# Ln and Exp for the division in both WKV layers, a weight column in the expert rows, accumulating gathers and another order in the last stage

## The chip, the cores and the metric

The kernel is one program on 1 core of one Trainium2 chip. Its time is the device time of one execution in microseconds (us). Five engines with an instruction stream each take part: PE (TensorE, matmuls and transposes), DVE (VectorE), ACT (ScalarE, activation functions), POOL (GpSimd) and SP (which here only issues DMAs). They wait for each other by counting semaphores. PSUM holds matmul results, SBUF everything else.

## The reference

Two layers of a network on x, 4 batches of T = 512 tokens with C = 512 channels, fp32. Cut to what is computed:

```python
def _bi_wkv(r, k, v, w, u, time_emb):              # r = x, k = v = fside
    tf = sigmoid(sum(time_emb, axis=-1))[:, None, None]
    decay = exp(-exp(w))[None, :] * (0.5 + 0.5 * tf[:, :, 0])
    ek = exp(minimum(k, 30.0)); ekv = ek * v
    # forward and backward recurrences  a = a * decay + ekv,  b = b * decay + ek
    euk = exp(minimum(u[None, None, :] + k, 30.0))
    num = nf + nb - ekv + euk * v
    den = df + db - ek + euk
    return sigmoid(r) * (num / maximum(den, 1e-08)) * (0.8 + 0.2 * tf)

def layer0_ffn(t):                                  # 16 experts, inner 352, top 2, shared inner 704
    weights, indices = top_k(softmax(t @ gate_w.T), 2)
    y = sum over experts of swiglu(t, w1[e], w3[e], w2[e]) * w_e
    return y + swiglu(t, sw1, sw3, sw2)             # swiglu: (silu(t @ wa.T) * (t @ wb.T)) @ wo.T

def layer1_ffn(x):                                  # inner 2048
    h = silu(bitlinear158(x, w1, b1))               # rms norm, int8 rows, ternary weights
    h = gelu(h, approximate=False)
    h = layer_norm(h, ln_g, ln_b)
    return bitlinear158(h, w2, b2)

x = x + layer0_ffn(_bi_wkv(x, fside, fside, L0 w, u, cond))
x = x + layer1_ffn(_bi_wkv(x, fside, fside, L1 w, u, cond))
```

## The kernel before

The program is written by hand, engine by engine, in three blocks that follow each other with a barrier; the order on each engine is the order of the code.

**Block m** (to about 372 us) makes layer 0's WKV, the gate and the shared expert. A unit u is one chunk of 128 channels (c = u % 4) of one batch (b = u // 4), a tile of 128 x 512; there are 16. All engines run a loop over b and c. On DVE iteration u clips k for unit u+2 (prep_dve), then mixes unit u+1 (mix_dve: four scans, two sums, max times gate, reciprocal L262, the product into mixed L266), then works on the hidden tiles of the shared expert of batch b-1 (hidden, L518 and L522; two tiles in each of the iterations c = 0, 1, 2). ACT's iteration: the high part of mixed (x_hi), copies of turned rows into tok, the exponentials of unit u+2 (prep_act; 1 + exp(-x) in place of the sigmoid), then in batch 0 the high parts of the shared weights (pieces), in batch 1 sums of |w| of layer 1, then tanh and high parts of the hidden tiles, and with c = 3 the evictions of the down products (evict). POOL makes the low parts and the products ev, uv (prep_pool) and issues the scatters of rows to xslots. SP loads x_in of unit u once mixed of unit u-2 is there, both being double-buffered. Every fp32r product is made of a high and a low part.

**Block e** (to about 822 us) runs 47 blocks of 128 rows through the experts: load rows_in from xslots, turn, up products, silu, down products, store to yslots. Three blocks (part 0, 1, 2) carry one unit of layer 1's WKV, 16 units: DVE clips, scans, sums, divides (reciprocal, ratio) and rounds one piece of the last FFN's weights; ACT makes the exponentials, the ternary copy of a piece (ternary), the gate's tanh (L917) and the parts of the rows. With the last block of a unit ACT waits for `rounded` ahead of that tanh. New expert weights, in 16 of the 47 blocks, are split into high and low parts by ACT and POOL (L844, L848).

**Block f** (to the end) is the last FFN, with 16 tiles t of 128 tokens. DVE's step: pre (L1358), z of tile t+4 (L1318), out (L1368), pre2 (L1374), combine of tile t+5 (L1310: x + both expert rows times their weights), beta, hid (L1385), amax (L1388), hq (L1395). ACT: tanh (L1259), Square, Gelu (L1267), negmu, Square, the quantised rows and the copies of turned rows from PSUM. POOL gathers the two expert rows of tile t+7 into ya and yb, and takes the small powers. LEAD = 5 is the tiles by which combine runs ahead, RING = 4 the buffers of z.

## Time and profile before

| | us |
|---|---|
| median of 3 runs | 1119.1 (1116.66 to 1121.54) |
| the profiled execution | 1120.05 |
| its span | 1118.3 |
| DVE busy | 917.1 (82%) |
| PE busy | 799.5 (71%) |
| ACT busy | 525.4 (47%) |
| POOL busy | 452.7 (40%) |

A busy share is a mean over the three blocks, which have different limits. In each of them the engines work in a loop in which one waits for another; the timeline of an engine shows the loop's length and where it stands idle. In square brackets behind an idle time is the engine and line that ended it. TensorE's clock was granted at 0.893 of full speed on average.

### The profile page before, as it was taken

Reading aid. Unit: us, or ns where it says so; the run is one execution under the profiler, and the core shown is the slowest. Engines: PE = TensorE matmul, PEld = TensorE weight load, DVE = VectorE, ACT = ScalarE, POOL = GpSimd, SP = SyncE. Lnnn points to the kernel's source line nnn. Section 1 sums busy time; section 2 is a strip of 40 time slices with the busy share of each in tenths; the row PEclk is TensorE's granted clock in tenths of the full one; section 3 lists DMA queues with packets and bytes.
Section 4 is the critical chain, followed back from the end, with each engine's and each line's share of the span. In section 5 each row is a group of like instructions: output and inputs, shape, how many; then the busy total and the mean of one; then the engine's idle time right before and its main releaser. Section 6 shows DMA issues by size and latency. Waiting matters only on the chain. (4 is left out here: it accounts for less than half of the span.)

```text
span 1118.3 us, 15391 instructions
## 1 busy us (share of the span) xinstructions
PE 799.5 (71%) x3948; PEld 610.0 (55%) x3949; DVE 917.1 (82%) x971; ACT 525.4 (47%) x858; POOL 452.7 (40%) x352
## 2 busy tenths in 40 slices
PE   1018859778999589949849769889834667678765
PEld 1017637557676477849749658778722333333332
DVE  6999994986831189989989979999926999999885
ACT  3335533323211344543534525454314888888884
POOL 3863313413257442453271554464044444552210
PEclk9999879889999899978969869999956799998998
DMA  3327662320034835544553555564157344431111
GB/s 119 99 78 240 231 216 76 132 85 1 20 123 170 281 118 173 192 130 165 185 157 134 176 169 166 169 211 157 39 191 185 74 97 103 104 91 42 38 38 38
DMA packets 66217, 145.81 MB, mean 130 GB/s; under 512 B 7731, under 2 KB 7731, under 8 KB 65907
## 3 DMA queue, kind: packets, MB, share of 16 engines
q1 hardware_dynamic: 56438, 120.02, 32.2%
q0 software_dynamic: 9728, 25.17, 8.8%
q8 instruction: 24, 0.39, 0.1%
q14 instruction: 27, 0.22, 0.1%
HBM read 103.75 MB, written 41.42 MB: 130 GB/s over the span
## 5 line engine op out<-in xcount | busy, mean ns | idle before, releaser
L1081 PE MATMUL ps<-wuh,ah 128*128 x376 | 138.1, 367 | 68.6 <-POOL wul L844 65.0
L844 POOL TENSOR_TENSOR wul<-rawu,wuh 128x704 f32 (+1 forms) x64 | 117.1, 1859 | 124.0 <-ACT wuh L887 124.0
L1081 PE MATMUL ps<-wul,ah 128*128 x376 | 131.2, 349 | 0.0
L1081 PE MATMUL ps<-wuh,al 128*128 x376 | 131.0, 348 | 0.0
L1081 PEld LDWEIGHTS ps<-wuh,ah 128*128 128x128 f32 x376 | 79.5, 211 | 78.8 <-issue 78.6
L848 POOL TENSOR_TENSOR wdl<-rawd,wdh 128x512 f32 (+3 forms) x48 | 68.5, 1454 | 95.1 <-ACT wdh L895 95.1
L1411 PE MATMUL ps_i<-wq,xqT 128*128 128x512 bf16 x256 | 76.1, 464 | 35.8 <-DVE pre L1358 34.7
L917 ACT ACTIVATE gatev<-ps 128x352 f32<-128x352 f32 x47 | 21.6, 460 | 130.5 <-DVE piece L1008 59.3
L1081 PEld LDWEIGHTS ps<-wul,ah 128*128 128x128 f32 x376 | 79.6, 212 | 0.1
L648 PE MATMUL ps_u<-xh,s13h 128*128 128x512 f32 (+1 forms) x192 | 79.6, 415 | 0.0
L1081 PEld LDWEIGHTS ps<-wuh,al 128*128 128x128 f32 x376 | 79.4, 211 | 0.0
L648 PE MATMUL ps_u<-xl,s13h 128*128 128x512 f32 (+1 forms) x192 | 78.1, 407 | 0.0
L648 PE MATMUL ps_u<-xh,s13l 128*128 128x512 f32 (+1 forms) x192 | 77.9, 406 | 0.0
L628 PE MATMUL ps_t<-ident,mixed 128*128 128x128 f32 x64 | 13.5, 347 | 85.9 <-DVE mixed L266 85.9
L392 POOL TENSOR_TENSOR hl<-hf,hh 128x512 fp32r<-128x512 f32 (+1 forms) x24 | 32.7, 1366 | 96.5 <-ACT hh L467 96.4
L887 ACT ACTIVATE wuh<-rawu 128x704 f32 (+1 forms) x64 | 48.4, 787 | 49.2 <-DMA rawu<-w 48.2
L1411 PEld LDWEIGHTS ps_i<-wq,xqT 128*128 128x128 bf16 x256 | 28.3, 115 | 78.7 <-issue 61.4
L1454 PE MATMUL ps_z<-wq,hqT 128*128 128x512 bf16 x256 | 61.4, 395 | 13.5 <-ACT hqT L1248 13.5
L1094 PE MATMUL ps_o<-wdh,bh 128*128 x141 | 60.9, 432 | 4.8 <-DVE bl L957 4.7
L518 DVE SCALAR_TENSOR_TENSOR th<-th,ps_u 128x512 f32<-128x512 f32 (+1 forms) x24 | 16.4, 683 | 57.5 <-ACT th L460 57.5
L661 PE MATMUL ps_y<-s2h,hh 128*128 128x512 f32 x96 | 43.9, 457 | 27.1 <-ACT y_sb L473 26.5
L1222 POOL TENSOR_TENSOR rstd<-msv,half 128x1 f32<-128x1 f32 x16 | 13.9, 870 | 111.1 <-ACT msv L1273 111.1
(214 smaller groups left out, 2400.6 us busy)
## 6 DMA issues: line engine op xcount, KB each, us to landing
rawu<-w SPq DMA_DIRECT2D x64, 352.0 KB, 4.1
rows_in<-xslots SPq DMA_DIRECT2D x47, 256.0 KB, 3.5
yslots<-y_sb SPq DMA_DIRECT2D x47, 256.0 KB, 2.4
xslots<-zero SPq DMA_DIRECT2D x9, 1280.0 KB, 6.9
k_in<-kT SPq DMA_DIRECT2D x32, 256.0 KB, 3.0
raw<-wp SPq DMA_DIRECT2D x16, 512.0 KB, 4.7
rawd<-w SPq DMA_DIRECT2D x32, 256.0 KB, 4.4
piece<-wp SPq DMA_DIRECT2D x16, 512.0 KB, 5.2
```

The lines of the kernel that those rows point to most:

```text
L392: pool.tensor_tensor(hl[0:r, f], hf[0:r, f % 2], f32(hh[0:r, f]), ALU.subtract).then_inc(s["h_lo"], 1)
L518: dve.scalar_tensor_tensor(out=th[0:r, f % 2], in0=th[0:r, f % 2], scalar=1.0, in1=ps_u[0:r, f % 2, 0], op0=ALU.add, op1=ALU.mult).then_in ...
L648: last = pe.matmul(ps_u[0:r, f % 2, w], l_, r_[:, b % 2, c], start=(c == 0 and i == 0), stop=(c == CK - 1 and i == 2))
L661: last = pe.matmul(ps_y[:], l_, r_, start=(f == 0 and i == 0), stop=(f == SFT - 1 and i == 2))
L844: pool.tensor_tensor(buffer(wul, n, j), rawu[:, j], f32(buffer(wuh, n, j)), ALU.subtract).then_inc(s["pool_lo"], 1)
L848: pool.tensor_tensor(buffer(wdl, n, j)[0:r], rawd[0:r, j], f32(buffer(wdh, n, j)[0:r]), ALU.subtract).then_inc(s["pool_lo"], 1)
L887: act.activation(buffer(wuh, n, j), rawu[:, j], ACT.Copy).then_inc(s["wu_hi"], 1)
L917: act.activation(gatev[:], ps_1[:, p, 0:F], ACT.Tanh, scale=0.5).then_inc(s["tanh"], 1)
L1081: last = pe.matmul(ps[:, p, 0:F], l_[:, p, c], r_, start=(c == 0 and k == 0), stop=(c == CK - 1 and k == 2))
L1094: last = pe.matmul(ps_o[:], l_[0:r, p, f], r_, start=(f == 0 and k == 0), stop=(f == FT - 1 and k == 2))
L1411: pe.matmul(ps_i[:, n * C:(n + 1) * C], xqT[:, t % 2, c], w1q[:, 2 * c + n // 2, (n % 2) * C:(n % 2 + 1) * C], start=c == 0, stop=False)
L1454: last = pe.matmul(ps_z[:], hqT[:, k], w2q[:, k // 2, (k % 2) * C:(k % 2 + 1) * C], start=k == 0, stop=k == IK - 1)
```

## The change

Block m: the sigmoid is made as 0.5 (1 + tanh(x/2)), with the half in a factor of the batch (half_out). 1/den is exp(-ln(den)) on ACT (invert_act), refined by one Newton step in divide_dve. On DVE iteration u is now: scans of unit u+2, division of unit u+1, clips of u+3, sums of u+2, hidden tiles. On ACT the preparation is that of u+3, and the inversion of u+2 stands behind it, ahead of pieces, sums and tanh. fw has two buffers. The rows that go to the experts have 513 columns, the last holding half the token's weight for that expert; all rows of k = 0 are scattered ahead of those of k = 1.

Block e: rows_in has the column too; ACT copies it (weigh) and the hidden product takes it as its factor in place of 0.5, so yslots holds rows that are weighted already. The division is like that of m: invert(u-1) on ACT in part 0, the three operations of finish on DVE in the same part. The ternary copy moves from part 2 to part 0, and the gate's tanh no longer waits for `rounded`. The WKV operations of a unit are spread differently over the three parts. POOL adds x to yshared by four accumulating DMAs of 1 MB.

Block f: combine is gone; the gathers accumulate into x1, the row of k = 0 first, that of k = 1 four steps later. The base rows are loaded in five groups. DVE's step is: pre(t), quantise(t-1), inverse, out(t-3), pre2(t), z(t+4), hid(t), stats; the down product is that of t-2, one step later, with two buffers of hqT. ACT's tanh of tile t+1 comes at the end of step t. Small operations go from ACT and DVE to POOL.

The diff, cut to its core:

```diff
-                dve.tensor_scalar(ofac[:], tf[:], 0.2, 0.8, ALU.mult, ALU.add).then_inc(s["tf"], 1)
+                dve.tensor_scalar(ofac[:], tf[:], -0.2, -0.8, ALU.mult, ALU.add).then_inc(s["tf"], 1)
+                dve.tensor_scalar(half_out, tf[:], -0.1, -0.4, ALU.mult, ALU.add).then_inc(s["tf"], 1)
...
             def prep_act(act, u):
                 p = u % 2
-                act.wait_ge(s["k_clipped"], u + 1)
+                act.wait_ge(s[f"x_in{p}"], landed(u))
+                act.activation(x_in[:, p], x_in[:, p], ACT.Tanh, scale=0.5).then_inc(s["gate"], 1)
+                act.wait_ge(s["clipped"], 2 * u + 1)
                 act.activation(ev[:, p, 1], ev[:, p, 1], ACT.Exp).then_inc(s["ek_ready"], 1)
-                act.wait_ge(s["uk_clipped"], u + 1)
+                act.wait_ge(s["clipped"], 2 * u + 2)
                 act.activation(uv[:, p, 1], uv[:, p, 1], ACT.Exp).then_inc(s["eu_ready"], 1)
-                act.wait_ge(s[f"x_in{p}"], landed(u))
-                act.activation(x_in[:, p], x_in[:, p], ACT.Exp, scale=-1.0).then_inc(s["ex"], 1)
-                act.wait_ge(s["ex"], 2 * u + 1)
-                act.activation(x_in[:, p], x_in[:, p], ACT.Copy, bias=1.0).then_inc(s["ex"], 1)
+            def invert_act(act, u):
+                p = u % 2
+                act.wait_ge(s["step"], 3 * u + 3)
+                act.activation(ev[:, p, 1], fw[:, p, 1], ACT.Ln).then_inc(s["inv"], 1)
+                act.wait_ge(s["inv"], 2 * u + 1)
+                act.activation(ev[:, p, 1], ev[:, p, 1], ACT.Exp, scale=-1.0).then_inc(s["inv"], 1)
...
+            def divide_dve(dve, u):
+                b, p = u // CK, u % 2
+                dve.wait_ge(s["inv"], 2 * u + 2)
+                dve.tensor_tensor(uv[:, p, 1], fw[:, p, 1], ev[:, p, 1], ALU.mult).then_inc(s["newton"], 1)
+                dve.scalar_tensor_tensor(out=fw[:, p, 0], in0=fw[:, p, 0], scalar=half_out[:, b:b + 1], in1=ev[:, p, 1],
+                                         op0=ALU.mult, op1=ALU.mult).then_inc(s["newton"], 1)
+                dve.wait_ge(s["newton"], 3 * u + 2)
+                dve.scalar_tensor_tensor(out=fw[:, p, 0], in0=uv[:, p, 1], scalar=-2.0, in1=fw[:, p, 0],
+                                         op0=ALU.add, op1=ALU.mult).then_inc(s["newton"], 1)
+                dve.wait_ge(s["gate"], u + 1)
                 wait(dve, s["mixed_read"], u - 1)
                 wait(dve, s["x_lo"], u - 1)
-                dve.scalar_tensor_tensor(out=mixed[:, p], in0=fw[:, 0], scalar=unit_out[:, b, c:c + 1], in1=fw[:, 1],
-                                         op0=ALU.mult, op1=ALU.mult).then_inc(s["mixed_ready"], 1)
+                dve.wait_ge(s["newton"], 3 * u + 3)
+                dve.scalar_tensor_tensor(out=mixed[:, p], in0=x_in[:, p], scalar=1.0, in1=fw[:, p, 0],
+                                         op0=ALU.add, op1=ALU.mult).then_inc(s["mixed_ready"], 1)
...
                     if n in (3, 7, 11):
-                        load(sp, n // 4 + 2)
+                        load(sp, n // 4 + 3)
...
                 prep_act(act, 1)
+                invert_act(act, 0)
+                prep_act(act, 2)
+                invert_act(act, 1)
                 for b in range(B + 1):
                     for c in range(CK):
                         if b == 2 and c == 0:
                             act.wait_ge(s["abs_summed"], NW)
                         if b < B:
                             x_hi(b, c)
+                        if CK * b + c + 3 < NUNIT:
+                            prep_act(act, CK * b + c + 3)
                         if CK * b + c + 2 < NUNIT:
-                            prep_act(act, CK * b + c + 2)
+                            invert_act(act, CK * b + c + 2)
...
                         u = CK * b + c
                         if u + 2 < NUNIT:
-                            prep_dve(dve, u + 2)
+                            scan_dve(dve, u + 2)
                         if u + 1 < NUNIT:
-                            mix_dve(dve, u + 1)
+                            divide_dve(dve, u + 1)
+                        if u + 3 < NUNIT:
+                            prep_dve(dve, u + 3)
+                        if u + 2 < NUNIT:
+                            sum_dve(dve, u + 2)
...
+                def add_x(b):
+                    wait(pool, s["x_added"], 16 * b)
+                    pool.dma_start(yshared[TT * b:TT * (b + 1)].rearrange("t p c -> p t c"),
+                                   x[TT * b:TT * (b + 1)].rearrange("t p c -> p t c"), accum_op=ALU.add).then_inc(s["x_added"], 16)
...
                         a_hi(i + 1, 1 - p, not is_first(i))
+                        weigh(i + 1, (part + 1) % NROWS)
                         with act.If(changed > 0):
                             split_up(i + 1, n)
-                    if part == PER - 1:
-                        act.wait_ge(s["rounded"], u + 1)
+                    if part == 0 and not is_first(u):
+                        invert(u - 1)
...
+                def invert(u):
+                    act.wait_ge(s["step"], 9 * u + 7)
+                    act.activation(bw[:, 0], fw[:, 1], ACT.Ln).then_inc(s["inv"], 1)
+                    act.wait_ge(s["inv"], 2 * u + 1)
+                    act.activation(bw[:, 0], bw[:, 0], ACT.Exp, scale=-1.0).then_inc(s["inv"], 1)
                 def ternary(m, p):
+                    act.wait_ge(s["rounded"], m + 1)
...
                 def finish(u):
-                    dve.wait_ge(s["step"], STEPS * u + 8)
-                    dve.scalar_tensor_tensor(out=ratio[:, ds(u)].rearrange("p a t -> p (a t)"), in0=fw[:, 0],
-                                             scalar=out1[:, ds(u)], in1=fw[:, 1],
-                                             op0=ALU.mult, op1=ALU.mult).then_inc(s["ratio"], 1)
+                    dve.wait_ge(s["inv"], 2 * u + 2)
+                    dve.tensor_tensor(bw[:, 1], fw[:, 1], bw[:, 0], ALU.mult).then_inc(s["step"], 1)
+                    dve.scalar_tensor_tensor(out=fw[:, 0], in0=fw[:, 0], scalar=out1[:, ds(u)], in1=bw[:, 0],
+                                             op0=ALU.mult, op1=ALU.mult).then_inc(s["step"], 1)
+                    dve.wait_ge(s["step"], STEPS * u + 9)
+                    dve.scalar_tensor_tensor(out=ratio[:, ds(u)].rearrange("p a t -> p (a t)"), in0=bw[:, 1],
+                                             scalar=-2.0, in1=fw[:, 0],
+                                             op0=ALU.add, op1=ALU.mult).then_inc(s["ratio"], 1)
...
+                def gather(t, k):
+                    for n, (a, _) in enumerate(loads):
+                        if t == a and k == 0:
+                            pool.wait_ge(s[f"base_in{n}"], 16)
+                    if k:
+                        pool.wait_ge(s[f"gathered0{t % RING}"], 16 * (t // RING + 1))
+                    wait(pool, s[f"gathered{k}{t % RING}"], 16 * (t // RING))
+                    pool.indirect_dma_start(x1[:, t], None, yslots, bass.IndirectOffsetOnAxis(
+                        ap=slot[:, k, t:t + 1], axis=0), compute_op=ALU.add).then_inc(s[f"gathered{k}{t % RING}"], 16)
...
+                    if there(t + 1):
+                        q = (t + 1) % 2
+                        act.wait_ge(s["up_done"], t + 2)
+                        wait(act, s["hq"], t)
+                        wait(act, s["sq"], t)
+                        act.activation(hid5[:, q], ps_i[:], ACT.Tanh, scale=col(halfalpha, t + 1)).then_inc(s["tanh"], 1)
...
+                def quantise(t):
+                    dve.wait_ge(s["normed"], t + 1)
+                    dve.tensor_reduce(col(amax2, t), hid5[:, t % 2], AX_X, ALU.max, apply_absolute_value=True).then_inc(s["tail"], 1)
+                    dve.wait_ge(s["tail"], 3 * t + 1)
+                    dve.tensor_scalar(col(m2, t), col(amax2, t), 1.0 / 127.0, TINY / 127.0, ALU.mult, ALU.max).then_inc(s["tail"], 1)
+                    dve.wait_ge(s["tail"], 3 * t + 2)
+                    dve.reciprocal(col(quant2, t), col(m2, t)).then_inc(s["tail"], 1)
+                    dve.wait_ge(s["tail"], 3 * t + 3)
+                    wait(dve, s["h_turned"], 2 * t)
+                    dve.tensor_scalar(hq[:], hid5[:, t % 2], col(quant2, t), ROUND16, ALU.mult, ALU.add).then_inc(s["hq"], 1)
```

In the order of ACT's instructions for block m, in an iteration with two hidden tiles (batch 2), stood before: xh is the high part of mixed, tok the copy of turned rows, ev and uv the exponentials, x_in the gate, th and hh the shared expert's tanh and high part.

```order
L448 ACTIVATE xh<-mixed 128x512
L452 ACTIVATE tok<-ps_t 128x4x128
L221 ACTIVATE ev<-ev 128x512
L223 ACTIVATE uv<-uv 128x512
L225 ACTIVATE x_in<-x_in 128x512
L227 ACTIVATE x_in<-x_in 128x512
L460 ACTIVATE th<-ps_u 128x512 x2
L467 ACTIVATE hh<-hf 128x512 x2
```

Now the same iteration of ACT has the gate first, and the inversion ev<-fw, ev<-ev:

```order
L480 ACTIVATE xh<-mixed 128x512
L484 ACTIVATE tok<-ps_t 128x4x128
L228 ACTIVATE x_in<-x_in 128x512
L230 ACTIVATE ev<-ev 128x512
L232 ACTIVATE uv<-uv 128x512
L238 ACT_TABLE_LOAD
L238 ACTIVATE ev<-fw 128x512
L240 ACT_TABLE_LOAD
L240 ACTIVATE ev<-ev 128x512
L492 ACTIVATE th<-ps_u 128x512 x2
L499 ACTIVATE hh<-hf 128x512 x2
```

Between the exponentials and the tanh of the hidden tiles there are now four instructions, two of them table loads.

On DVE the iteration of block m was, from the clips to the hidden tiles (fw and bw the scans' results, each row of the scans standing for a pair; the order prints them as SCALAR_TENSOR_TENSOR):

```order
L214 TENSOR_SCALAR ev<-k_in 128x512
L215 TENSOR_SCALAR uv<-k_in,wu_sb 128x512
L244 SCALAR_TENSOR_TENSOR fw<-ps_d,ev 128x512 x2
L247 SCALAR_TENSOR_TENSOR bw<-ps_d,ev 128x512 x2
L251 SCALAR_TENSOR_TENSOR fw<-bw,decay,fw 128x2x511
L255 TENSOR_TENSOR fw<-fw,uv 128x1024
L259 SCALAR_TENSOR_TENSOR fw<-fw,x_in 128x512
L262 RECIPROCAL fw<-fw 128x512
L266 SCALAR_TENSOR_TENSOR mixed<-fw,unit_out 128x512
L518 SCALAR_TENSOR_TENSOR th<-th,ps_u 128x512
L522 SCALAR_TENSOR_TENSOR hf<-th,ps_u 128x512
```

Now the iteration begins with the scans of unit u+2, and the four operations of the division of unit u+1 (L278 to L288) stand ahead of the clips:

```order
L256 SCALAR_TENSOR_TENSOR fw<-ps_d,ev 128x512 x2
L259 SCALAR_TENSOR_TENSOR bw<-ps_d,ev 128x512 x2
L278 TENSOR_TENSOR uv<-fw,ev 128x512
L279 SCALAR_TENSOR_TENSOR fw<-fw,weight,ev 128x512
L282 SCALAR_TENSOR_TENSOR fw<-uv,fw 128x512
L288 SCALAR_TENSOR_TENSOR mixed<-x_in,fw 128x512
L221 TENSOR_SCALAR ev<-k_in 128x512
L222 TENSOR_SCALAR uv<-k_in,wu_sb 128x512
L266 SCALAR_TENSOR_TENSOR fw<-bw,decay,fw 128x2x511
L270 TENSOR_TENSOR fw<-fw,uv 128x1024
L272 TENSOR_SCALAR fw<-fw 128x512
L555 SCALAR_TENSOR_TENSOR th<-th,ps_u 128x512
```

The reciprocal L262 is gone, and the sums of a unit stand ahead of the hidden tiles, its division behind the next unit's scans.

On ACT in a step of block f, before, starting with the tanh of tile t (L1259); L1280 and L1288 are the sum of squares and the quantised row of z, L1292 the sigmoid for z, L1298 and L1299 the turned rows for the next up product:

```order
L1259 ACTIVATE hid_9947<-ps_i,halfalpha 128x2048
L1262 ACTIVATE junk,hsum<-hid_9947 128x2048
L1264 ACTIVATE ms_9985<-hsum 128x1
L1267 ACTIVATE hid_9947,gsum<-pre,halfalpha 128x2048
L1269 ACTIVATE negmu<-gsum 128x1
L1271 ACTIVATE junk,vsum<-hid_9947,negmu 128x2048
L1273 ACTIVATE msv<-vsum 128x1
L1248 ACTIVATE hqT<-ps_k 128x1024
L1280 ACTIVATE junk_9967,ssq<-z_9954 128x512
L1288 ACTIVATE xq<-z_9954,quant_9973 128x512
L1292 ACTIVATE sig<-x_9946 128x512
L1248 ACTIVATE hqT<-ps_k 128x1024
```

Now the step starts with Gelu (L1347), and the tanh of the next tile is L1374:

```order
L1347 ACTIVATE hid_10660,gsum<-pre,halfalpha 128x2048
L1349 ACTIVATE negmu<-gsum 128x1
L1351 ACTIVATE junk,vsum<-hid_10660,negmu 128x2048
L1353 ACTIVATE msv<-vsum 128x1
L1358 ACTIVATE junk_10678,ssq<-z_10665 128x512
L1362 ACTIVATE xq<-z_10665,quant_10684 128x512
L1338 ACTIVATE hqT<-ps_k 128x1024
L1368 ACTIVATE sig<-x_10659 128x512
L1374 ACTIVATE hid_10660<-ps_i,halfalpha 128x2048
L1378 ACTIVATE xqT<-ps_m 128x512
L1379 ACTIVATE arow<-ps_m 128x128
L1338 ACTIVATE hqT<-ps_k 128x1024
```

The tanh moved from the head of a step to behind the quantised row and the sigmoid of later tiles, and half of the turn (L1338) behind it.

## Rows read from the trace of the kernel before

**Rows 1.** The page's first part: busy time, share of the span, instructions.

```profile
PE 799.5 (71%) x3948; PEld 610.0 (55%) x3949; DVE 917.1 (82%) x971; ACT 525.4 (47%) x858; POOL 452.7 (40%) x352
```

**Rows 2.** DVE's timeline in m: start, us, engine, line, operation, count.

```profile
185.09 0.82 DVE L214 TENSOR_SCALAR ev<-k_in 128x512 f32<-128x512 f32 x1
...
186.23 2.33 DVE L244 TENSOR_TENSOR_SCAN fw<-ps_d,ev 128x512 f32<-128x512 f32 x2
...
190.82 1.48 DVE L251 SCALAR_TENSOR_TENSOR fw<-bw,decay,fw 128x1022 f32<-128x1022 f32 x1
...
194.39 3.35 DVE L262 RECIPROCAL fw<-fw 128x512 f32<-128x512 f32 x1
197.78 0.75 DVE L266 SCALAR_TENSOR_TENSOR mixed<-fw,unit_out 128x512 f32<-128x512 f32 x1
198.45 0.68 DVE L518 SCALAR_TENSOR_TENSOR th<-th,ps_u 128x512 f32<-128x512 f32 x1
...
201.09 1.06 DVE L214 TENSOR_SCALAR ev<-k_in 128x512 f32<-128x512 f32 x1
...
218.15 1.26 DVE L214 TENSOR_SCALAR ev<-k_in 128x512 f32<-128x512 f32 x1
```

**Rows 3.** DVE's timeline in e, two units without new weights.

```profile
518.79 0.51 DVE L962 SCALAR_TENSOR_TENSOR gatev<-gatev,ps 128x352 f32<-128x352 f32 x1
...
539.46 0.52 DVE L962 SCALAR_TENSOR_TENSOR gatev<-gatev,ps 128x352 f32<-128x352 f32 x1
```

**Rows 4.** The line of pre, its sixteen instructions; then DVE's timeline in f.

```profile
L1358 DVE SCALAR_TENSOR_TENSOR pre<-hid,ps_i x16: 2279/2281/2289, 866.5 to 1092.7; 128x2048 f32<-128x2048 f32 x16
...
963.51 2.35 DVE L1374 SCALAR_TENSOR_TENSOR pre<-hid,negmu,lng_sb 128x2048 f32<-128x2048 f32 x1 [0.42 <-ACT negmu L1269]
...
969.78 2.29 DVE L1388 TENSOR_REDUCE amax<-hid 128x1 f32<-128x2048 f32 x1
...
973.70 2.28 DVE L1358 SCALAR_TENSOR_TENSOR pre<-hid,ps_i 128x2048 f32<-128x2048 f32 x1
...
1050.59 2.29 DVE L1358 SCALAR_TENSOR_TENSOR pre<-hid,ps_i 128x2048 f32<-128x2048 f32 x1
```

**Rows 5.** ACT's timeline at the first tile of f.

```profile
864.46 1.97 ACT L1259 ACTIVATE hid<-ps_i,halfalpha 128x2048 f32<-128x2048 f32 x1
866.45 1.28 ACT L1267 ACT_TABLE_LOAD   x1
868.78 2.00 ACT L1267 ACTIVATE hid<-pre,halfalpha 128x2048 f32<-128x2048 f32 x1 [1.05 <-DVE pre L1358]
```

**Rows 6.** Tile x_in: duration ns min/median/max, first and last start; then landing.

```profile
L225 ACT ACTIVATE x_in<-x_in x16: 613/617/631, 9.7 to 265.4; 128x512 f32<-128x512 f32 x16
...
L259 DVE SCALAR_TENSOR_TENSOR fw<-fw,x_in x16: 691/692/2036, 19.5 to 285.9; 128x512 f32<-128x512 f32 x16
...
DMA to landing us min/median/max: 2.4/2.7/4.3
```

**Rows 7.** POOL's timeline in m, batch 0.

```profile
45.79 8.96 POOL L428 TENSOR_TENSOR s13l<-stage,s13h 128x704 fp32r<-128x704 f32 x4
```

**Rows 8.** PE's timeline in m, the first shared-expert product.

```profile
89.48 0.77 PE L648 MATMUL ps_u<-xh,s13h 128*128 128x512 f32 x1
```

**Rows 9.** ACT's timeline in m, batch 2: first eviction, then the next tanh.

```profile
225.05 0.58 ACT L473 ACTIVATE y_sb<-ps_y 128x512 f32<-128x512 f32 x1
...
255.27 0.60 ACT L460 ACTIVATE th<-ps_u 128x512 f32<-128x512 f32 x1 [3.14 <-PE ps_u L648]
```

**Rows 10.** Busy time by windows, the turn to f; the last two are DMA share, GB/s.

```profile
830.00:835.00 5.00, 0.00 (x0) 0.00 (x0) 0.00 (x0) 0.00 (x0) 4.25 (x5) 0.50 1.02 354
```

**Rows 11.** ACT's timeline in f, one step.

```profile
966.65 0.62 ACT L1280 ACTIVATE junk<-z 128x512 bf16<-128x512 f32 x1
...
969.93 1.98 ACT L1259 ACTIVATE hid<-ps_i,halfalpha 128x2048 f32<-128x2048 f32 x1
```

**Rows 12.** PE's timeline in f, the last down product.

```profile
1111.39 3.63 PE L1454 MATMUL ps_z<-wq,hqT 128*128 128x512 bf16 x16 [1.12 <-ACT hqT L1248]
```

363 lines of the change are left out of this document (186 added, 177 removed).

## Prediction

> **What bounds the kernel now.** I read the page first, then the timeline of DVE in each of the three stages (m: layer-0 WKV, shared expert and routing, to about 372 us; e: the 47 expert blocks with layer-1 WKV, to about 822; f: the last FFN), then ACT's, then what two lines and one tile wait for. The page's first part gives DVE 82% of the span, PE 71%, ACT 47% [rows 1]. Within a stage it is a loop that counts. A tile iteration of m is 16.0 us from one first clip to the next, nearly all of it DVE's own work, and 17.06 in the next [rows 2]; a unit of e (three blocks) with no new weights takes 20.67 [rows 3]; a step of f takes (1092.7-866.5)/15 = 15.08 on average, through DVE and ACT by turns [rows 4]. The profiled execution took 1120.05 (span 1118.3), the median is 1119.1, so I sum against 1120 and take off 1 at the end.
>
> **Part 1: the division in m.** Out of DVE goes the reciprocal of 3.35; its neighbour for the output (0.75) becomes four 128x512 operations of 0.68 to 0.75, about 2.9 [rows 2]. Onto ACT comes, per unit, Ln and Exp with a table load ahead of each. A load is 1.28 in its only steady row, between two activations [rows 5]; an activation of 128x512 is 0.62 [rows 6]. So the inversion is 1.28 + 0.6 + 1.28 + 0.6 = 3.8 of ACT, in a row. ACT has that time on average. What matters is where it stands: ahead of the tanh of the hidden tiles, after the gate of unit u+3, and between sum(u+2) and those tiles on DVE.
>
> The loop, from iteration start S on DVE (first scan): four scans 4.6 [rows 2], divide(u+1) 2.9, so mixed(u+1) is there at S+7.5. Only then may SP load x_in(u+3), since x_in has two buffers; it lands 2.7 later [rows 6], S+10.2. ACT's tanh of it and the two exponentials stand in line ahead of the inversion: S+12.0. DVE's clips and sum(u+2) are done then too: 7.5 + 1.3 + 3.2 = 12.0, with the 3.2 from the second operand after the scans to the reciprocal, less the product that leaves [rows 2]. Ln and Exp with their loads end at S+15.8, the first tanh of the tiles at 16.4, and two tiles on DVE (2.65, [rows 2]) at S+19.0. Without the wait DVE would need 4.6 + 2.9 + 1.3 + 3.2 + 2.65 = 14.65. Against 16.0 and 17.06 the iteration becomes about 2.5 longer. In batch 1 two sums of |w| stand ahead of the tanh as well (a 128x1024 activation each, taken at 0.95): +4.4.
>
> Batch 0 has no tiles but 4 splits of weights on POOL per iteration, 8.96 in one row, beside which DVE's product with x_in went from 0.69 to 2.04 [rows 6, 7]. Scans read one operand from PSUM and kept their 2.3. The divide's four operations now lie there: 4.6 + 4 x 2.04 + load 2.7 + gate and exponential 1.2 + POOL's product 1.3 = 18.0, against some 15.6. With pieces turned to their high part only behind the inversion, PE's first shared-expert product, at 89.48 [rows 8], comes some 17 later: +18.5 at the start of the second tile iteration.
>
> In the fourth iteration of each batch (down products) the evictions of ps_y stand behind the inversion too. Before, the first came at 225.05, 6.9 after the iteration's start at 218.15 [rows 2, 9]. In the new order it can't come before S+15.8. In batch 1, with the sums of |w| ahead of it too, that is some 9 late (S+24 against S+15); in batch 2, 8.9 late, of which the PE and store waits ahead of 255.27 [rows 9] take about half: +4. The last batch loses less, since its last iterations have no scans: -3 in all.
>
> Sum for m: 18.5 (batch 0) + 2 x 4.4 + 9.3 (batch 1) + 2 x 2.5 + 4 (batch 2) - 3 (batch 3) = **+42**. Its ends: -12 if the inversion is hidden (8 iterations x 1.4), +55 if nothing is absorbed.
>
> At one place a rule can be weighed. The contention shows as 0.69 against 2.04 in rows of this trace. The Trainium skill, "SBUF — State Buffer", section "SBUF: two separate sides", says that DVE operations with two operands in SBUF and GpSimd's reads take a shared port pair as an exclusive lock, so the later one blocks in full; by that, each of the four operations would wait for the rest of a POOL operation, up to 2.24. The trace agrees in size; the sum goes by the 2.04.
>
> **Part 2: the weight column in m.** Rows get 513 columns, scattered first for k=0, in two halves. The scatters lie beside PE's last down products; DVE's column operation and POOL's two are each under 1 us. 0, between -2 and +3.
>
> **Part 3: the division in e.** DVE per unit loses 3.35 + 0.75 and gets three operations of 0.7: -1.9. But ACT's chain from the clips of the next unit (part 2) to the gate tanh of part 0 is now: two exponentials 1.2, expert look-ups 0.8 (an estimate from the gaps there), high part of the next rows 0.6, weight copy 0.2, inversion 3.8, tanh 0.5: 7.1, while DVE has about 4.0 of its own to do. It waits 3.1; net +1.2 per unit on 20.67, x 16 = 19. Most units meet new weights, where DVE is held by POOL's splitting anyway and the wait falls partly inside; I take a third, **+6**. Ends: -20 (the wait wholly inside: 11 to 16 units x -1.9, less small gains) and +22. The four accumulating DMAs of x (1 MB each) come where DMA is at 0.4 to 0.6; weights have a whole block's lead. 0 to +4, within that.
>
> **Part 4: the last stage.** Two combines per step (0.75 each) leave DVE; gathers add straight into x1, many steps ahead, so no queue item is late in the steady part. Prologue: rstd of the first group stands on POOL behind a gather that waits for the base load of group 4, in a stretch where the window's DMA share is 1.02, at 354 GB/s [rows 10]; +8, between 0 and +12. Steady step from pre at P: pre 2.28, quantise(t-1) 3.92 (969.78 to 973.70), pre2 2.35 [rows 4], out 0.7 and z 0.7 in the form of [rows 2]: z(t+4) is ready at P+9.9, 0.9 later in every second step. On ACT behind it: Square of z, xq, half a turn and the sigmoid's tanh, 2.65, then the tanh of the next tile 1.98 [rows 11], and the next pre: P+14.5, or 15.4: mean 14.95. Against 15.08 that is -2 over 15 steps; where z no longer stands (before, the steps from 1050.59 to 1092.7 took 14.03 each [rows 4]; now 11.8, four of them) -9. Sum -11. Drain: a whole down product of 3.63 now stands between the last turn and the last down product [rows 12], and the last quantise comes later: +5. f: 8 - 11 + 5 = **+2**, from -10 to +14. If DVE's own work alone mattered, the step would be 13.5.
>
> **The sum.** 1120 + 42 + 6 + 2 = 1170 for the profiled execution, 1169 against the median.
>
> **Rivals.**
> (a) All is hidden: the inversion ends inside the next scans in every stage, and DVE's own work is the bound. It speaks for it that ACT is busy only 47%, with DVE at 82% [rows 1]; against it, that in m the tiles' tanh stands behind the inversion on ACT, so the scans of the next unit can't cover it. It decides where x_in lands before S+8 and the chain ends before DVE wants the first tile, S+12. m -12, e -22, f -16 (15 x (15.08-13.5) = 24, less 8): 1070, with 1060 to 1105 between it and the next. Chance 0.15.
> (b) Price in m, gains behind: m +30, since the gate's load may land sooner (2.4) and PE's waits absorb part, e -14 and f -14, as DVE's work sets both loops: 1122; 1105 to 1135. Chance 0.18, of which 0.05 faster, 0.07 within 0.5%, 0.06 slower.
> (c) A switch of tables costs more than its row. Behind the load, which ends at 867.73, ACT next starts at 868.78; the row gives the 1.05 to DVE's pre, but it may hide a cost of ACT's own [rows 5]. It decides wherever that is over 0.2. With 1.05 on each of two loads: 12 iterations of m x 2.1 = 25, and 16 units x 2.1 = 34: 1228 with the sum above. Against it: the load itself began 0.02 after the activation ahead of it ended. Chance 0.09.
> (d) The change needs fewer loads than the order shows. Then each inversion is 1.28 shorter: m -15 over twelve iterations, e -6 to 0: 1148. But the compiled order has a load at each of the two functions. Chance 0.03, inside the forecast's range.
> The Trainium skill, "ScalarE: Activation LUTs", section "What ACT_TABLE_LOAD costs", gives some 1283 ns for the load and 1380 ns of drain for a switch; by that (c) would be 1246. The trace agrees on the load (1.28) and shows no drain ahead of it. The same page, section "Table sets: the hidden batching unit", says that one set holds both Ln and Exp, which would be (d); the order of the compiled program speaks against it.
>
> **How the numbers follow.** Forecast (1135 to 1200) 0.55, (a) 0.15, (b) 0.18, (c) 0.09, (d) 0.03. A difference under 0.5% (5.6 us) is about what measurements of this kernel can't tell from none. Faster: 0.15 + 0.05 = 0.20. Same: 0.07. Slower: 0.73. The range leaves out (a) and half of (c): 1105 to 1208.
>
> **What would show it.** m: the first clip-to-clip distance of a tile iteration near 19 rather than 16, and DVE idle ahead of the hidden tile's first operation, released by ACT's tanh; PE's first shared product near 106; the end of m some 40 later. e: a clean unit of 21.8 and DVE idle ahead of the hidden operation of part 0. f: steps of 14.9, with pre released by the tanh. Table loads: ACT idle behind them where its input is ready would show (c). Wrong would be the forecast if the sum for unit u+2 is done much before S+12, or if DVE's idle time in m doesn't grow by at least 20 us.

## The result and the profile after

The changed kernel took 1219.68 us (median, 1218.9 to 1220.66), the one before 1120.32 beside it: a ratio of 1.0883, 95% interval 1.0836 to 1.093. The change costs 99 us where 50 were forecast, and the time lies above the range (1105 to 1208). The profiled execution of the change took 1219.15, its span is 1217.4.

Where a block begins can be read on DVE: the first operation of block e is a memset of hid, that of block f the small operation that makes wh. With the first and last pre of f this gives a table that I use for every kernel below (us, one profiled execution each):

| kernel | m | e | f | of it to the first pre | 15 steps | from the last pre | span |
|---|---|---|---|---|---|---|---|
| before | 372.8 | 450.5 | 295.0 | 43.2 | 226.2 | 25.6 | 1118.3 |
| after | 429.5 | 481.0 | 306.9 | 66.4 | 209.1 | 31.4 | 1217.4 |
| difference | +56.7 | +30.5 | +11.9 | +23.2 | -17.1 | +5.8 | +99.1 |
| forecast | +42 | +6 | +2 | +8 | -11 | +5 | +50 |

Busy time after, from the page's first part, to be held against [rows 1]:

```profile
PE 805.7 (66%) x3931; PEld 620.0 (51%) x3949; DVE 825.7 (68%) x973; ACT 634.4 (52%) x993; POOL 490.7 (40%) x382
```

DVE lost 91 us of work (917.1 to 825.7) and ACT gained 109. All that DVE no longer does, and 99 more, is waiting. The granted clock fell from 0.893 to 0.861, but PE's busy time grew by only 6 us, and two runs below give back 29 and 24 us at the clock of the change (e8_e_noload 0.863, e9_m_sums 0.864), so the clock is not the cause. The view of waits of DVE for block m of the change, from 100 to its end, says for what it waited; its columns are engine and line, what it waited for, us in total, times and the longest:

```profile
DVE th L555 <- ACT th L492: 128.2, 18, 27.8
```

Before, the same operation waited 57.5 us in all for that tanh. A tile iteration of batch 2, which was 16.0 and 17.06 [rows 2], reads so on DVE now:

```profile
232.13 2.33 DVE L256 TENSOR_TENSOR_SCAN fw<-ps_d,ev 128x512 f32<-128x512 f32 x2
...
238.80 0.69 DVE L288 SCALAR_TENSOR_TENSOR mixed<-x_in,fw 128x512 f32<-128x512 f32 x1
...
242.98 0.43 DVE L272 TENSOR_SCALAR fw<-fw 128x512 f32<-128x512 f32 x1
248.26 0.69 DVE L555 SCALAR_TENSOR_TENSOR th<-th,ps_u 128x512 f32<-128x512 f32 x1 [4.86 <-ACT th L492]
...
250.91 2.33 DVE L256 TENSOR_TENSOR_SCAN fw<-ps_d,ev 128x512 f32<-128x512 f32 x2
...
267.15 0.69 DVE L555 SCALAR_TENSOR_TENSOR th<-th,ps_u 128x512 f32<-128x512 f32 x1 [4.97 <-ACT th L492]
...
269.79 2.32 DVE L256 TENSOR_TENSOR_SCAN fw<-ps_d,ev 128x512 f32<-128x512 f32 x2
```

From scan to scan these are 18.8 and 18.9, forecast as 19.0; the division is done 7.4 after the start (7.5 worked out), and DVE idles 4.86 ahead of the hidden tile, released by ACT's tanh. ACT in the same iteration:

```profile
242.19 0.63 ACT L228 ACTIVATE x_in<-x_in 128x512 f32<-128x512 f32 x1 [8.30 <-DMA x_in<-xT]
...
243.88 1.28 ACT L238 ACT_TABLE_LOAD   x1
245.18 0.63 ACT L238 ACTIVATE ev<-fw 128x512 f32<-128x512 f32 x1
245.82 1.28 ACT L240 ACT_TABLE_LOAD   x1
247.12 0.63 ACT L240 ACTIVATE ev<-ev 128x512 f32<-128x512 f32 x1
247.65 1.07 ACT L492 ACTIVATE th<-ps_u 128x512 f32<-128x512 f32 x2
```

The gate comes 2.7 after its load was issued at 239.52, and two exponentials follow it. The inversion takes the 3.9 from 243.88 to 247.75, and the tanh stands behind it. This also answers a question that [rows 5] left open: Ln starts 0.02 after its table load has ended, and the activation behind the second load too. Nothing is added to the 1.28 of a load.

In the first tile iteration of batch 1 the same chain is 30.1 long, 98.38 to 128.45. SP's timeline and ACT's:

```profile
104.03 0.80 SPq L380 DMA_DIRECT2D raw<-wp  x2
104.87 0.43 SPq L397 DMA_DIRECT2D xrows<-zero  x1
107.90 0.34 SPq L205 DMA_DIRECT2D x_in<-xT  x1
```

```profile
117.45 0.63 ACT L228 ACTIVATE x_in<-x_in 128x512 f32<-128x512 f32 x1 [14.49 <-DMA x_in<-xT]
...
119.14 1.28 ACT L238 ACT_TABLE_LOAD   x1
120.44 0.63 ACT L238 ACTIVATE ev<-fw 128x512 f32<-128x512 f32 x1
...
125.20 1.06 ACT L492 ACTIVATE th<-ps_u 128x512 f32<-128x512 f32 x2
```

The load of x_in was issued at 107.90, behind two loads of w (1 MB) and a zero fill of 1.28 MB (the DMA that clears the expert rows), and came 9.5 later, not 2.7 [rows 6]. In the windows view the stretch from 110 to 120 has a DMA share of 1.04 (columns as in [rows 10]):

```profile
110.00:120.00 10.00, 8.72 (x45) 7.27 (x44) 1.65 (x2) 2.53 (x4) 1.32 (x2) 1.00 1.04 244
```

The zero fills themselves became slower. The pages of before, of the change and of e1_m_recip, which keeps the 513 columns but has no Ln and Exp in block m, give for them (KB each, median us to landing):

```profile
xslots<-zero SPq DMA_DIRECT2D x9, 1280.0 KB, 6.9
...
xrows<-zero SPq DMA_DIRECT2D x9, 1282.5 KB, 12.0
...
xrows<-zero SPq DMA_DIRECT2D x9, 1282.5 KB, 11.6
```

The loads of w went with them, from 4.7 to 7.0 in the change and 6.6 in e1, and so did POOL's scatters of the expert rows, from 2.7 to 4.1 and 4.3. Each of these rows is four bytes longer than before, 0.2% more data. e14_f_order, with the rows of before, has 7.0, 4.5 and 2.7.

In block e the waits of DVE are, for the change, and below it for the kernel before:

```profile
DVE gatev L1035 <- ACT gatev L984: 76.1, 21, 9.2
```

```profile
DVE gatev L962 <- ACT gatev L917: 21.4, 8, 5.6
```

The gate's tanh is waited for 21 times instead of 8, 54.7 us more. The clean unit of [rows 3] reads so now:

```profile
585.09 0.50 DVE L1035 SCALAR_TENSOR_TENSOR gatev<-gatev,ps 128x352 f32<-128x352 f32 x1
...
606.76 0.52 DVE L1035 SCALAR_TENSOR_TENSOR gatev<-gatev,ps 128x352 f32<-128x352 f32 x1
```

It takes 21.67, where 21.8 were forecast and 20.67 were taken before. But over nearly all of block e, from this operation in the first block of rows to the same one 45 blocks on, the time grew from 405.7 to 434.5, 1.9 for each of 15 units: the units with new weights lost more than the clean one, not less. Such a unit (ACT's timeline):

```profile
702.30 2.82 ACT L953 ACTIVATE wuh<-rawu 128x704 f32 x4
705.14 1.28 ACT L1001 ACT_TABLE_LOAD   x1
706.43 0.63 ACT L1001 ACTIVATE bw<-fw 128x512 f32<-128x512 f32 x1
707.08 1.28 ACT L1003 ACT_TABLE_LOAD   x1
708.37 0.63 ACT L1003 ACTIVATE bw<-bw 128x512 f32<-128x512 f32 x1
708.91 0.45 ACT L984 ACTIVATE gatev<-ps 128x352 f32<-128x352 f32 x1
```

ACT turns four pieces of weights to their high part (2.82) and then inverts, with the gate's tanh behind both. What POOL and PE need from ACT next, the high parts of the down weights and then of the next block's, comes behind all of that: POOL's wait for the high parts of the down weights is 109.7 us in this block, against 95.1 before.

The start of block f on POOL, where three waits for base loads stand:

```profile
922.66 2.40 POOL L1284 DMA_INDIRECT x<-yslots,slot  x1 [3.28 <-DMA x<-yshared]
...
934.37 1.54 POOL L1284 DMA_INDIRECT x<-yslots,slot  x1 [7.47 <-DMA x<-yshared]
...
959.31 1.54 POOL L1284 DMA_INDIRECT x<-yslots,slot  x1 [10.49 <-DMA x<-yshared]
...
963.03 0.73 POOL L1326 TENSOR_TENSOR rstd<-ms,half 128x2 f32<-128x2 f32 x1
```

And a steady step of f, from pre to pre, on DVE (15.2 here, 14.4 for every second one), against [rows 4]:

```profile
1030.99 2.29 DVE L1451 SCALAR_TENSOR_TENSOR pre<-hid,ps_i 128x2048 f32<-128x2048 f32 x1 [1.43 <-ACT hid L1374]
...
1038.53 2.34 DVE L1470 SCALAR_TENSOR_TENSOR pre<-hid,negmu,lng_sb 128x2048 f32<-128x2048 f32 x1
1040.79 0.68 DVE L1395 SCALAR_TENSOR_TENSOR z<-sig,ps_rt 128x512 f32<-128x512 f32 x1
...
1042.11 2.34 DVE L1477 SCALAR_TENSOR_TENSOR hid<-pre,rstd,lnb_sb 128x2048 f32<-128x2048 f32 x1
1046.15 2.29 DVE L1451 SCALAR_TENSOR_TENSOR pre<-hid,ps_i 128x2048 f32<-128x2048 f32 x1 [1.71 <-ACT hid L1374]
```

### The profile page after: what moved, and what is told of

Its sections match the earlier page's. It is cut to its first block and busy times, and to the rows that moved or that the text cites. A ratio compares the mean times of both kernels' runs of the same rounds, so it can differ in the third digit from the quotient of the medians.

```text
span 1217.4 us, 15585 instructions
## 1 busy us (share of the span) xinstructions
PE 805.7 (66%) x3931; PEld 620.0 (51%) x3949; DVE 825.7 (68%) x973; ACT 634.4 (52%) x993; POOL 490.7 (40%) x382
## 5 line engine op out<-in xcount | busy, mean ns | idle before, releaser
L894 POOL TENSOR_TENSOR wul<-rawu,wuh 128x704 f32 (+1 forms) x64 | 113.9, 1808 | 127.3 <-ACT wuh L953 127.3
L898 POOL TENSOR_TENSOR wdl<-rawd,wdh 128x512 f32 (+3 forms) x48 | 73.2, 1552 | 109.7 <-ACT wdh L961 109.7
L555 DVE SCALAR_TENSOR_TENSOR th<-th,ps_u 128x512 f32<-128x512 f32 (+1 forms) x24 | 16.4, 685 | 128.2 <-ACT th L492 128.2
L1284 POOL DMA_INDIRECT x<-yslots,slot x32 | 52.5, 1642 | 89.2 <-DMA x<-yshared 82.3
L1494 PE MATMUL ps_i<-wq,xqT 128*128 128x512 bf16 x253 | 65.8, 418 | 15.9 <-DVE pre L1451 15.4
L1035 DVE SCALAR_TENSOR_TENSOR gatev<-gatev,ps 128x352 f32<-128x352 f32 x47 | 24.0, 511 | 76.1 <-ACT gatev L984 76.1
L1537 PE MATMUL ps_z<-wq,hqT 128*128 128x512 bf16 x242 | 66.5, 435 | 3.2 <-issue 2.0
## 6 DMA issues: line engine op xcount, KB each, us to landing
xrows<-zero SPq DMA_DIRECT2D x9, 1282.5 KB, 12.0
```

What stands on the lines that cost most here:

```text
L894: pool.tensor_tensor(buffer(wul, n, j), rawu[:, j], f32(buffer(wuh, n, j)), ALU.subtract).then_inc(s["pool_lo"], 1)
L898: pool.tensor_tensor(buffer(wdl, n, j)[0:r], rawd[0:r, j], f32(buffer(wdh, n, j)[0:r]), ALU.subtract).then_inc(s["pool_lo"], 1)
L1284: pool.indirect_dma_start(x1[:, t], None, yslots, bass.IndirectOffsetOnAxis(ap=slot[:, k, t:t + 1], axis=0), compute_op=ALU.add).then_inc( ...
L1494: pe.matmul(ps_i[:, n * C:(n + 1) * C], xqT[:, t % 2, c], w1q[:, 2 * c + n // 2, (n % 2) * C:(n % 2 + 1) * C], start=c == 0, stop=False)
L1537: last = pe.matmul(ps_z[:], hqT[:, t % 2, k], w2q[:, k // 2, (k % 2) * C:(k % 2 + 1) * C], start=k == 0, stop=k == IK - 1)
```

## The experiments

Each ratio is to the kernel before, run on the same chip beside it. Times of stages are from one profile each; the same code of block m differs by up to 2.5 us from profile to profile (379.2 in e1, 381.7 in e11).

| run | median us | ratio to before | m | e | f | to first pre | 15 steps |
|---|---|---|---|---|---|---|---|
| e1_m_recip | 1166.7 | 1.0405 (1.0344 to 1.0466) | 379.2 | 480.8 | 306.7 | 66.3 | 209.0 |
| e2_e_recip | 1191.5 | 1.0626 (1.0574 to 1.0678) | 429.5 | 454.5 | 305.1 | 66.1 | 209.3 |
| e3_f_before | 1205.9 | 1.0755 (1.0677 to 1.0832) | 431.7 | 480.6 | 294.7 | 43.6 | 224.7 |
| e4_f_rstd | 1209.3 | 1.0785 (1.0722 to 1.0847) | 429.7 | 479.8 | 299.8 | 59.3 | 209.1 |
| e5_m_gate | 1218.5 | 1.0883 (1.0809 to 1.0957) | 431.8 | 480.2 | 307.2 | 66.7 | 209.1 |
| e6_m_order | 1209.1 | 1.0799 (1.0743 to 1.0854) | 420.2 | 481.0 | 306.9 | 66.4 | 209.1 |
| e7_m_noload | 1228.3 | 1.097 (1.0913 to 1.1027) | 407.2 | 513.7 | 304.8 | 65.8 | 209.3 |
| e8_e_noload | 1190.6 | 1.0634 (1.0566 to 1.0703) | 429.4 | 452.6 | 304.9 | 65.7 | 209.4 |
| e9_m_sums | 1195.9 | 1.067 (1.0639 to 1.0701) | 403.8 | 481.5 | 308.4 | 67.9 | 209.1 |
| e10_f_pro | 1200.3 | 1.0708 (1.0671 to 1.0746) | 431.9 | 480.0 | 289.6 | 49.0 | 209.2 |
| e11_no_div | 1124.7 | 1.0037 (1.0022 to 1.0051) | 381.7 | 455.1 | 288.9 | 48.4 | 209.1 |
| e12_e_after_tanh | 1217.3 | 1.086 (1.0825 to 1.0896) | 429.7 | 480.8 | 307.4 | 66.9 | 209.1 |
| e13_no_div_sig | 1119.4 | 0.9988 (0.9969 to 1.0007) | 381.9 | 454.8 | 282.5 | 48.5 | 204.3 |
| e14_f_order | 1103.9 | 0.9864 (0.9838 to 0.989) | 373.7 | 450.5 | 276.4 | 38.4 | 208.3 |

### Which part costs what: e1, e2, e3

Layer 0's division undone (mix_dve is that of before, with the reciprocal):

```diff
                         if u + 2 < NUNIT:
-                            scan_dve(dve, u + 2)
-                        if u + 1 < NUNIT:
-                            divide_dve(dve, u + 1)
-                        if u + 3 < NUNIT:
-                            prep_dve(dve, u + 3)
-                        if u + 2 < NUNIT:
-                            sum_dve(dve, u + 2)
+                            prep_dve(dve, u + 2)
+                        if u + 1 < NUNIT:
+                            mix_dve(dve, u + 1)
```

> The change with layer 0's division undone: block m has the reciprocal, the order of work and the single fw of before, but keeps the weight column and the halved scatters. Theory (the inversion on ACT ahead of the hidden tiles costs the time in m, and the loads of x_in wait for it): m ends near 376, some 54 earlier than in the change (429.5), and e and f are as in the change (481 and 307), total near 1166. Rival (the column, the larger zero fill and the scatters cost it): m stays above 400.

Layer 1's division undone (the reciprocal in part 2):

```diff
-                    if part == 0 and not is_first(u):
-                        invert(u - 1)
+                        dve.reciprocal(fw[:, 1], fw[:, 1]).then_inc(s["step"], 1)
```

> The change with layer 1's division undone: block e has the reciprocal, the spread over three parts and the places of the ternary copy of before, but keeps the weight column, its copy on ACT and the four accumulating DMAs. Theory (the inversion ahead of the gate's tanh costs the time in e): e takes 453, 28 less than in the change (481), total near 1191. Rival (weight copy and accumulating DMAs cost it): e stays above 470.

The last stage of before:

```diff
-                        gather(t + LEAD + 6, 0)
+                dve.scalar_tensor_tensor(out=x1[:, t], in0=rows_[:, p], scalar=1.0, in1=x1[:, t],
+                                         op0=ALU.mult, op1=ALU.add).then_inc(s["summed"], 1)
-                        add_x(b)
```

> The change with the last stage of before: combine with a factor of 1, gathers into buffers, x added there and not in block e, order of before. Theory (the gathers' chain in the prologue costs 23, the new order gives back 17, the drain takes 6): f takes 295, 12 less than in the change, total near 1208. Rival (the accumulating DMAs in e cost time there): e falls below 478 too.

m falls by 50.3 of its 56.7, e by 26.5 of its 30.5, f by 12.2 of 11.9, and in each run the two other blocks stay where they were within 2.2. Together that is 89.0, and 6.4 of m and 4.0 of e are left, so the 99 us can be told block by block. e1 and e2 undo the division together with the order and the spread of work that came with it; what they keep is the weight column, with its longer rows, and in e its copy and the DMAs of x. For m the trace of e1 says where the 6.4 arise. In batch 1 a sum of |w| waits for w, first in the kernel before, then in e1 (ACT's timelines):

```profile
151.08 1.06 ACT L478 ACTIVATE junk<-raw 128x1024 bf16<-128x1024 f32 x1 [3.32 <-DMA raw<-wp]
...
154.34 1.06 ACT L493 ACTIVATE junk<-raw 128x1024 bf16<-128x1024 f32 x1 [6.23 <-DMA raw<-wp]
```

The first hidden tile of batch 2 is 3.2 later for it (181.50 against 178.32). Another 2.7 come behind the last hidden tile, where the last scatter lands 5.2 after its start instead of 3.0, and the block ends 3.2 to 3.3 after that in both kernels. So at least most of the 6.4 is the longer rows' slower DMAs; no run has the column in rows of another length. The 4.0 of e were not split further. The accumulating DMAs of x in e cost nothing that can be seen (481.0 with, 480.6 without them).

### Place or amount: e7, e8, e12

No table loads in m, and no table loads in e. Tanh in place of Ln needs no load; in m the factor of Exp is changed as well. Neither kernel computes the division any more, and e7 is read for m alone:

```diff
-                act.activation(ev[:, p, 1], fw[:, p, 1], ACT.Ln).then_inc(s["inv"], 1)
+                act.activation(ev[:, p, 1], fw[:, p, 1], ACT.Tanh).then_inc(s["inv"], 1)
...
-                    act.activation(bw[:, 0], fw[:, 1], ACT.Ln).then_inc(s["inv"], 1)
+                    act.activation(bw[:, 0], fw[:, 1], ACT.Tanh).then_inc(s["inv"], 1)
```

> The change with Tanh in place of Ln in block m, which needs no other table, so that block m's 32 table loads are gone and every activation stays; the division is then not one (the result of layer 0 is another), and the routing in block e is another too, so only m's time is read. Theory (a load costs what its row shows, 1.28, wherever the chain is the bound): a tile iteration of batch 2 falls from 18.8 to 16.3, m by 25 to 38. Rival (c) of the prediction (up to 1.05 more per load): it falls by 4.6 or to what DVE needs, 14.7, and m by over 45.

> The change with Tanh in place of Ln in block e, so that its table loads are gone and every activation stays; layer 1's division is then not one, the routing is that of the change. Theory (2.56 less on the chain to the gate's tanh in each of 16 units, down to what DVE or the weights need): e falls from 481 to 447 to 458. Rival (the rows' weight copy, the other spread over the parts): e stays above 470.

The inversion of e behind the gate's tanh:

```diff
-                    if part == 0 and not is_first(u):
-                        invert(u - 1)
                     act.wait_ge(s["up_done"], i + 2)
...
                         b_hi(i - 1, 1 - p)
+                    if part == 0 and not is_first(u):
+                        invert(u - 1)
```

> The change with one move in block e: in part 0 the inversion stands on ACT behind the gate's tanh and the high part of the hidden rows, not ahead of them. Theory of place (what costs is that the gate's tanh, and behind it the hidden product, the splits of new weights and PE, wait for the inversion): e falls from 481 to 465 to 472. Theory of amount (the 2.56 of table loads lie on the loop wherever they stand, as DVE waits for the inverse in the same part): e stays at 476 to 484.

In e7 a tile iteration of batch 2 is 16.0 (219.30 to 235.33), 2.8 less, and m 22.3 less: the iteration fell by the loads' 2.56 and a little more, and m came out a little under the lower end of what was expected. The first two tile iterations behind the start of batch 1 shrank by only 0.5 and 1.9 (21.8 and 22.7 to 21.3 and 20.8), so something else takes over there (below). Rival (c) of the prediction, which would have given 1228, is refuted here and by the rows above, though its number came near the result. In e8 block e is back at 452.6: its 28.4 are nearly all of what e had lost. That is 1.9 for each of 15 inversions inside the loop. Two activations per inversion are still there and cost little that can be seen: 452.6 is 2.1 over the kernel before.

e12 was to decide between place and amount in e. The waits for the tanh fell to 34.1, and as much turned up at the division:

```profile
DVE gatev L1035 <- ACT gatev L982: 34.1, 12, 10.4
DVE bw L1061 <- ACT bw L1003: 34.1, 15, 2.7
```

The sum is 68.2 against 76.1, e is 480.8 against 481.0. So it makes no difference whether the inversion stands ahead of the gate's tanh or behind it. In both kernels it stands ahead of the down weights' high parts, and POOL's wait for these is as long in e12 (108.6) as in the change (109.7), but 93.9 in e2 and 95.2 in e8. An inversion behind ACT's work on the weights was not tried.

### The loop of batch 1 in m: e5, e6, e9

The gate a unit later:

```diff
             def prep_act(act, u):
-                act.activation(x_in[:, p], x_in[:, p], ACT.Tanh, scale=0.5).then_inc(s["gate"], 1)
...
                             invert_act(act, CK * b + c + 2)
+                            gate_act(act, CK * b + c + 2)
```

> The change with one move in block m: ACT's tanh of x_in (the gate) of a unit stands behind that unit's inversion, one iteration later, so that neither the exponentials nor the inversion wait for the load of x_in. Theory A (in batches 0 and 1 the time is lost in waits for x_in's load, which took 9.5 behind the zero fill and the loads of w): m falls from 429.5 to 405 to 415, the first tile iteration of batch 1 from 30 to some 22; a tile iteration of batch 2 stays at 18.8, since the sums end as late as the exponentials. Theory B (the inversion's own place is all that costs): m stays within 4 of 429.

The sums ahead of the division, the inversion ahead of the exponentials:

```diff
+                        if u + 2 < NUNIT:
+                            sum_dve(dve, u + 2)
                         if u + 1 < NUNIT:
                             divide_dve(dve, u + 1)
...
-                        if CK * b + c + 3 < NUNIT:
-                            prep_act(act, CK * b + c + 3)
                         if CK * b + c + 2 < NUNIT:
                             invert_act(act, CK * b + c + 2)
...
                             tanh(b - 1, f)
+                        if b and CK * b + c + 3 < NUNIT:
+                            prep_act(act, CK * b + c + 3)
```

> As the run before, and on DVE the sums of unit u+2 ahead of the division of u+1, on ACT the inversion ahead of the exponentials, and these behind the tanh of the hidden tiles. Theory (the chain sums, inversion, tanh, hidden tiles sets the loop): the inversion starts 3.2 to 4 earlier, a tile iteration of batch 2 falls from 18.8 to 16 to 16.5, m to 385 to 400. Rival (a switch of tables or ACT's own load is the bound): a tile iteration stays above 18.

And the sums of |w| out of the way of the tanh:

```diff
                         if b == 1:
-                            sum_abs(4 * c)
-                            sum_abs(4 * c + 1)
...
                         if b == 1:
+                            sum_abs(4 * c)
+                            sum_abs(4 * c + 1)
                             sum_abs(4 * c + 2)
```

> The kernel e6_m_order with one more move in block m: in batch 1 all four sums of |w| stand on ACT behind the tanh and the high parts of the hidden tiles, none ahead of them. Theory (in batch 1 the tanh waits for sums, these for loads of w, and these in SP's queue for the load of x_in and so for the division): the tile iterations of batch 1 fall from 25.7 to 17 to 20, m from 420.2 to 402 to 410. Rival (the inversion alone sets batch 1's loop too): they stay above 23, m within 4 of 420.

e5 refutes what I then held of x_in: without that wait the first tile came only 3.4 earlier (122.43 against 125.81), and m didn't fall at all (431.8). In e6 it came at 107.69, 18.1 earlier, but most of that was lost again. In e6 a tile iteration of batch 2 is 14.2, even better than expected and less than before the change, and that of batch 1 got worse, 26.0 (113.73 to 139.74) against 21.8 in the change. ACT's timeline in e6 shows why:

```profile
127.20 0.61 ACT L235 ACTIVATE x_in<-x_in 128x512 f32<-128x512 f32 x1
133.97 1.06 ACT L513 ACTIVATE junk<-raw 128x1024 bf16<-128x1024 f32 x1 [6.16 <-DMA raw<-wp]
...
136.48 1.07 ACT L495 ACTIVATE th<-ps_u 128x512 f32<-128x512 f32 x2
```

The tanh waits for sums of |w|, these wait 6.2 for the loads of w, and SP issues those behind the load of x_in, which waits for the division. In e9 two such iterations are 16.7 and 22.2, where 17 to 20 were expected, and m is 403.8. So another order takes back 25.7 (429.5 to 403.8) of the 50.3 us that the division costs in m: 9.3 by the moves of e6, and 16.4 by the sums of |w| once those are made. In the order of the change, the table loads are worth 22.3; the loads and the order were not taken away together.

### The last stage: e4, e10, e13

POOL's rstd of the first layer ahead of the gathers of its step:

```diff
+                    g = t + LEAD - 1
+                    if there(g) and g % 2:
...
+                        pool.tensor_tensor(rstd1[:, v], ms1[:, v], half[:, v], ALU.pow).then_inc(s["rstd1"], 1)
                     if there(t + LEAD + 6):
                         gather(t + LEAD + 6, 0)
```

> The change with one move: POOL's two small operations for rstd of the first layer stand ahead of the two gathers of a step in place of behind them. Theory (the first of them, done at 963.8, stood behind a gather that waited 10.5 for the base load of tiles 8 to 15): the first pre comes 10 to 14 earlier after the start of f than the 66.4 of the change, total near 1207. Rival (the gathers' data or the turned ratio come too late anyway): under 4 us.

On top of it, tile 0's second row two steps behind its first, and base load 3 ahead of the norm's factors:

```diff
-                    if there(t + LEAD + 2):
-                        gather(t + LEAD + 2, 1)
+                    if there(t + LEAD + 4):
+                        gather(t + LEAD + 4, 1)
...
                 base(2)
+                base(3)
                 sp.dma_start(lng_sb[:], lng.to_broadcast([P, INNER])).then_inc(s["rows_in"], 16)
                 sp.dma_start(lnb_sb[:], lnb.to_broadcast([P, INNER])).then_inc(s["rows_in"], 16)
-                base(3)
```

> The kernel e4_f_rstd with two more moves in block f: the second gather of a tile follows the first by two steps in place of four, and the base load of tiles 4 to 7 goes ahead of the loads of the norm's factors. Theory (tile 0's second row waits in POOL's queue behind the first gather of tile 4 and so behind that base load and 2 MB of factors): the first z comes 6 to 10 earlier than 31.7 after the start of f, the first pre at 48 to 53 in place of 59.3, f near 291. Rival (the accumulating gathers' own time bounds the prologue): the first pre stays above 57.

e4 gives 7.1, less than the 10 to 14 expected: rstd comes at 948.4 in place of 963.0, but the tanh of tile 0 then stands on ACT behind a sigmoid that waits 6.84 for a gather, which stands behind the same base load. e10 gives another 10.3 with its two moves, and the first z comes 24.3 after the start of f, 7.4 earlier than in e4. Together they take 17.4 of the 23.2 back. What is left, 5.8 over before, was not taken apart.

The sigmoid's tanh behind the tanh of the next tile, here against e11_no_div (below):

```diff
-                    if there(t + LEAD):
...
-                        act.activation(sig[:, (t + LEAD) % 2], x1[:, t + LEAD], ACT.Tanh, scale=0.5).then_inc(s["sigx"], 1)
                     if there(t + 1):
                         act.activation(hid5[:, q], ps_i[:], ACT.Tanh, scale=col(halfalpha, t + 1)).then_inc(s["tanh"], 1)
...
+                    if there(t + LEAD):
...
+                        act.activation(sig[:, (t + LEAD) % 2], x1[:, t + LEAD], ACT.Tanh, scale=0.5).then_inc(s["sigx"], 1)
                     if there(t):
                         act.wait_ge(s["normed"], t + 1)
```

> The kernel e11_no_div with one move in block f: on ACT the sigmoid's tanh for tile t+5 stands behind the tanh of tile t+1 and the copies of turned rows, not ahead of them. Theory (ACT's chain behind z sets the step): each of the 11 steps with z gets 0.5 to 0.6 shorter, the 15 steps 202 to 204 in place of 209.1, total 1116 to 1120. Rival (DVE's or PE's work sets it): the 15 steps stay above 207.

The 15 steps fall from 209.1 to 204.3, 0.3 above the range that was expected. ACT's chain behind z sets the step, as the prediction had it.

### Without the divisions, and the order alone: e11, e14

Both divisions undone, with the last stage of e10:

> Both divisions undone (as in e1 and e2), and block f as in e10_f_pro: what is left of the change is the weight column, the accumulating gathers and the new order of f. Expected: m 379, e 454, f 289 to 293, total 1122 to 1128, so no faster than before within 0.5%: the column costs m and e about 10, which f gives back only if its prologue is mended. If the columns' cost shrinks by itself, 1114.

e11 is 0.37% slower than before, its interval just above 1. With e13's move it is level with before (0.9988, interval across 1).

e14 leaves the division and the weight column out altogether; its combine is that of before, two operations on DVE, now behind hid:

```diff
+                    if there(t + LEAD):
+                        combine(t + LEAD)
                     g = t + LEAD - 1
                     if there(g) and g % 2:
                         stats(group_of[g])
```

> Blocks m and e of before, untouched, and in block f the new order alone, with the sigmoid where e13 has it: gathers into buffers (three of each) and DVE's two combines are kept, behind hid at the end of DVE's step; the down product is one step later as in the change. Theory (the gain of f comes from the order: DVE needs 13.3 + 1.5 = 14.8 a step, the prologue stays at 43 to 45): 15 steps 212 to 217, f 286 to 292, total 1110 to 1117, faster than both kernels. Rival (the gain is that of the two combines taken away): the 15 steps stay above 222, total 1120 to 1126.

1103.92, 1.4% under the kernel before, more than expected. DVE's timeline in one of its steps, pre to pre:

```profile
940.84 0.68 DVE L1328 SCALAR_TENSOR_TENSOR z<-sig,ps_rt 128x512 f32<-128x512 f32 x1
...
942.15 2.34 DVE L1410 SCALAR_TENSOR_TENSOR hid<-pre,rstd,lnb_sb 128x2048 f32<-128x2048 f32 x1
944.41 0.75 DVE L1320 SCALAR_TENSOR_TENSOR x<-ya,weight,x 128x512 f32<-128x512 f32 x1
945.20 0.75 DVE L1320 SCALAR_TENSOR_TENSOR x<-yb,weight,x 128x512 f32<-128x512 f32 x1
...
946.18 2.29 DVE L1384 SCALAR_TENSOR_TENSOR pre<-hid,ps_i 128x2048 f32<-128x2048 f32 x1
```

DVE has no idle time from z to the next pre, with both combines in it, and the 15 steps take 208.3, less than the 209.1 of the change. Its first pre comes after 38.4, earlier than in the kernel before (43.2), where I had expected no gain. The gain of the last stage comes from the order, together with the small operations that went from ACT and DVE to POOL, and the accumulating gathers and their column aren't needed for it.

## Why the prediction was wrong

The direction was right, and so were the steady loops of m and f; the size was not: +50 forecast, +99 measured. By its steps:

- **Part 3, e: +6 forecast, +30.5 measured. This is the step that failed most.** The price of a clean unit was right (21.8 against 21.67). The fault is "the wait falls partly inside; I take a third": in the units with new weights the price was not covered but grew, to 1.9 on the average of all units, and even the upper end, 22, was too low. ACT itself splits the new weights on the same chain, behind the inversion, so POOL's wait for ACT's high parts rose from 95.1 to 109.7, and fell back to 93.9 and 95.2 without the division (e2) and without the loads (e8). The division with its spread of work is 26.5 of the 30.5. The other 4.0 stay open.
- **Part 1, m: +42 forecast (its terms add up to 42.6), +56.7 measured, of which e1 gives 50.3 to the division.** The steady tile iteration was right: 19.0 against 18.8 in batch 2, and +4.4 (2.5, and two sums of 0.95) for each of two iterations in batch 1 against +4.8 and +5.4. The term that was mis-sized most is the start. PE's first shared product came 14.6 later (104.05), less than the 17 forecast, but then the first tile iteration took 30.1, against 17.0 from clip to clip before. The forecast took 2.7 for x_in's load, which took 9.5 there, and left out the loads of w, which stand in the same queue as x_in's load, and the sums that wait for them. Measured at the first hidden tile of each batch, the delay is 26.1 (batch 1), 47.0 (batch 2) and 54.6 (batch 3), where the steps of the prediction give 18.5, 36.6 and 45.6. The last batch, taken at -3, came to +2.1, and the 2.7 behind its last tile are in e1 as well, without the division.
- **Part 2, the column: 0 forecast, -2 to +3, and 6.4 measured in e1.** The term was put at nothing because the operations for the column are short. What most of it goes back to is the rows' DMAs: zero fills of 11.6 for 6.9, scatters of 4.3 for 2.7.
- **Part 4, f: +2 forecast, +11.9 measured.** The prologue was mis-sized: +8, at most +12, against +23.2. The prediction had one wait in POOL's queue (worth 7.1 in e4) and left out that tile 0's second row stands four steps behind its first, behind a base load that itself stands behind 2 MB of factors (10.3 in e10, which changes both). Steps: -11 forecast, -17.1 measured. The -11 holds by two slips that cancel: the mean of 15.08 is compared with steps that have a z, though it includes the short ones at the end, and there are three steps without a z, not four. By its own step times, 12 of 14.95 and 3 of 11.8, the forecast is 214.8, which is 11.4 under before. Against that the first two steps were 4.7 shorter in sum (11.5 and 13.7), the other ten with a z 2.7 shorter (15.2 and 14.4 by turns, the last 13.9), and the last three 1.7 longer. Drain: +5 against +5.8.
- **Rivals.** (a) rested on cover by the scans; DVE's waits for ACT's tanh more than doubled, which refutes it. (b) had gains of 14 each in e and f, which came to +30.5 and +11.9. (c) gave 1228, the nearest number, and is wrong as a mechanism: a load costs 1.28 and what stands behind it starts at once. The Trainium skill, "ScalarE: Activation LUTs", section "What ACT_TABLE_LOAD costs", adds 1380 ns of drain to each switch; the rows above show none (the load of 243.88 ended at 245.16, Ln began at 245.18), so the measurement decides against it here. (d) didn't come true: there were two loads in each of the 32 inversions. The Trainium skill, same page, section "Table sets: the hidden batching unit", has one set for Ln and Exp together; this program as compiled made no use of that.

## What to carry to other kernels

Moving work from a busy engine to an idle one helps only where the idle one has slack at that point of the loop; an inversion of 3.8 us on ACT, at 47% busy, cost more than the 3.35 us reciprocal that it replaced. A wait on one engine is hidden by another's work only where that other work doesn't need the waiting engine, so before costing a wait as hidden, list what the covering work needs: here the division in e cost 20.5 more than forecast, of the 49 that were missed. Follow every DMA that a moved step triggers through its queue: the sums of |w| that waited in a ring through SP's queue were worth 16.4 in e9, and the gather behind a base load up to 10.3 in e10. A changed row length is a change to every DMA of these rows. When a change is a bundle, undo its parts one at a time: the reordered last stage alone is worth 1.4%, and the rest hid it.

## What the runs showed of the hardware

- A table load took 1.28 us in each of the 66 rows of the change. In the 64 of the inversions it started 0.02 after the end of the operation ahead of it, and where its input was ready the activation behind it started 0.01 to 0.02 after the load's end.
- A load of 256 KB issued behind 2.3 MB of other transfers landed after 9.5 us, with the DMA share at 1.04 and 244 GB/s; the median of the 16 such loads is 2.7.
- DMAs of rows of 513 fp32 numbers landed later than those of 512: fills of 1282.5 KB after 11.6 us (e1) and 12.0 (the change), fills of 1280 KB after 6.9 (before) and 7.0 (e14); scatters after 4.3 and 4.1, against 2.7 in both. Scatters of the longer rows also stand in another order, so the fills are the cleaner comparison.
- Two-operand operations of 128x512 on DVE stood at 0.67 to 0.75 and went up to 1.8 beside POOL's work (DVE's rows of 1.35, 1.79 and 1.67 at 333.40, 334.68 and 336.50 in the change; the pairs of scans at 715.14 and 717.98, also beside POOL, kept 2.3), about what [rows 6] had shown with 2.04.
